# Perceiver layer: self-attention and feed-forward in one block, with the feed-forward started in the self-attention's last tiles

## The chip, the cores and the metric

The kernel runs on one core of a Trainium2 chip. The metric is the device time of one execution in microseconds. The engines named below are TensorE (PE, with its weight loads PEld), VectorE (DVE), ScalarE (ACT), GpSimd (POOL) and SyncE (SP, which here only starts transfers).

## What is computed

One layer on x of 64 sequences of 64 tokens, 256 wide, with a context of 64 x 256 tokens:

```python
x = x + xattn(layernorm(x), ctx, ctx, Wq, bq, Wk, bk, Wv, bv, Wo, bo)   # 16 heads of 16
x = x + attn(layernorm(x), w_qkv, b_qkv, w_out, b_out)                  # causal, 16 heads
x = x + ffn(layernorm(x), w_gate, w_up, w_down)                         # inner width 1024

def ffn(x, w_gate, w_up, w_down):
    gate = silu(bitlinear(x, w_gate))
    up = bitlinear(x, w_up)
    return bitlinear(gate * up, w_down)

def bitlinear(x, w):        # activations rounded to 8 bits by row, weights to -1, 0, 1 times one scale
    return einsum('bsi,oi->bso', act_quant(x), weight_quant(w))
```

`act_quant` scales each token's row by 127 over its largest absolute value, rounds, clips and scales back.

## The kernel before

The 4096 tokens are 32 tiles (NT) of 128 tokens, two sequences each. All of x stays on the chip in `x_all`. The kernel goes over the 32 tiles three times: the cross-attention (to about 570 us), the self-attention (to about 782 us), the feed-forward (to the end). Each engine has its own instruction list, written out by hand in the order in which it works; semaphores (`wait_ge`, `then_inc`) tie the lists together. Nothing is reordered by a planner. Cross-attention and self-attention are one `nc.Block()`; the feed-forward is a second one, and every engine must have reached the end of the first before the second starts.

**The self-attention**, `body2(t)` on each engine:

- TensorE: `pe_scores2(t+1)` (L696 adds the causal mask by a product, L703 the 16 score products), `pe_transpose2(t)` (L714, eight transposes of the probabilities into banks 1 and 2), a projection of k or q of a later pair of tiles (L665, into bank 3), `pe_r2(t)` (L726, transposes of the row factors `rm`), `pe_out2(t-1)` (L750, the output projection), `pe_v2(t+2)` (L684), `pe_xt2(t+5)` (L656), `pe_pv2(t)` (L739, probabilities times v).
- VectorE: `dve_o2(t-1)` (L780), `dve_max2(t+1)` (L758) and `dve_sub2(t+1)` (L763), statistics of a later tile, `dve_y2(t-1)` (L785, the residual addition), `dve_sum2(t+1)` (L768, L772), `dve_xn` of a later tile, `dve_v2(t+2)` (L791).
- ScalarE: `act_v2(t)` (L826, four copies), `act_pt2(t)` (L844, two copies of transposed probabilities), `act_exp2(t+1)` (L838), `act_r2(t)` (L834), the bias copies of k or q (L808, L816), `act_xt2(t+5)`.
- GpSimd: `pool_rm2(t)` (L866), `pool_kbd4(t+2)` (L858, k spread over heads, in `w_all`), `pool_rstd(t+6)` (L511), `pool_xl(t+5)` (L851), `pool_xb2(t+6)`.

The steps wait for each other thus: scores of tile t need kbd4(t) and q; the exponential needs max and sub; pv(t) needs the copies of v, of the transposed probabilities and of `r_sb`; r2(t) needs rm2(t), which needs the row sums; out2(t) needs o2(t), which needs pv(t).

**The seam.** When body2(31) is done on VectorE, `dve_quant_x(0)` makes the third normalisation of tile 0 (mean and variance L391, L393; xn L403; largest value L910; L917, L921), with GpSimd's `pool_rstd3` (L966, L511) between, then comes `dve_o2(31)`, then `dve_quant_x(1)` and `dve_y2(31)`. ScalarE quantises (`act_scale_x`, L1011, into `xq`), TensorE turns `xq` (L1040), ScalarE copies it to `xqT` (L1017). GpSimd makes the factors `fgu` (L991).

**The feed-forward**, per tile: gate and up products (L1053, each two halves of 512 columns, gate into banks 1 and 2, up into 3 and 4), Silu of each gate half on ScalarE (L1026), the product with up on VectorE (`dve_hid`, L934, called hid product here), its largest value (L939), its quantisation on GpSimd (L1003), its transposes (L1064, banks 5 and 6) and copies (L1033), the down product (L1073), the scaling (L957) and the residual addition on GpSimd (L961), and the transfer out from SP's list.

Of the kernel before, what the change touches and what calls it, by code (L numbers as in the profile page):

```python
# [44 lines left out]
def block_kernel(nc, x, ctx_t, wq, bq, wk, bk, wv, bv, wo, bo, w_qkv, b_qk, b_v2, w_out, b_out,  # L45
# [8 lines left out]
    with ctx:  # L54
# [850 lines left out]
        g_ps, u_ps, h_ps = bank[1:3], bank[3:5], bank[5:7]  # L905
        u_both = psum[:, 3:5, :].rearrange("p a b -> p (a b)")
# [15 lines left out]

        def dve_quant_x(v, t):
            dve_mean(v, LN3, t, at(t))
            dve_xn(v, LN3, t, at(t), xs_done)
            dve_absmax_x(v, t)
            dve_scale_x(v, t)
# [90 lines left out]

        def act_silu(a, t, par):
            a.wait_ge(fgu_done, t + 1)  # L1020
            if not isinstance(t, int) or t > 1:
                a.wait_ge(hs_done, t - 1)
            for n in range(2):
                half = slice(n * 512, (n + 1) * 512)
                a.wait_ge(gate_mm, t * 2 + n + 1)
                nc.scalar.activation(hid[par][:, half], g_ps[n], ACT.Silu,  # L1026
                                     scale=fgu[par][:, 0:1]).then_inc(silu_done, 1)
# [14 lines left out]

        def pe_gate_up(pe, t):
            pe.wait_ge(xqt_ev, t + 1)
            for w, ps, sem_ in ((wg_b, g_ps, gate_mm), (wu_b, u_ps, up_mm)):
                for n in range(2):
                    if not isinstance(t, int) or t > 0:
                        if sem_ is gate_mm:
                            pe.wait_ge(silu_done, t * 2 + n - 1)
                        elif n == 0:  # L1050
                            pe.wait_ge(hid_done, t)
                    for k in range(KT):
                        last = nc.tensor.matmul(ps[n], xqT[:, k, :],  # L1053
                                                w[:, k, n * 512:(n + 1) * 512],
                                                start=k == 0, stop=k == KT - 1)
                    last.then_inc(sem_, 1)
# [11 lines left out]
        def pe_down(pe, t):  # L1068
            pe.wait_ge(dn_done, t)
            for k in range(IT):  # L1070
# [9 lines left out]
        with nc.Block() as block:  # L1080
            @block.sync
            def _(sp_):
# [30 lines left out]
                body(NT - 2, 0, ahead2=False)  # L1113

            @block.tensor
            def _(pe):
# [117 lines left out]
                for t in range(NT - 8, NT):  # L1234
                    body2(t, t // 2, t % 4, ahead5=t + 5 < NT, project=t + 3 < NT,
                          ahead2=t + 2 < NT, ahead1=t + 1 < NT)
                pe_xq(pe, 0)
                pe_out2(pe, NT - 1, NT)

            @block.vector  # L1240
            def _(v):
# [112 lines left out]
                def body2(t):  # L1354
# [7 lines left out]
                    if t > 0:  # L1362
                        dve_y2(v, t - 1)
                    if t + 1 < NT:
# [8 lines left out]
                v.wait_ge(xt2_mm, NT)  # L1373
                dve_quant_x(v, 0)
                dve_o2(v, NT - 1)
                dve_quant_x(v, 1)
                dve_y2(v, NT - 1)

            @block.scalar
            def _(a):  # L1380
# [90 lines left out]
                act_scale_x(a, 1)  # L1471

            @block.gpsimd
            def _(p):
# [78 lines left out]
                for t in range(NT):  # L1553
                    body2(t)
                pool_rstd3(p, 0)
                pool_fgu(p, 0, 0)
                pool_rstd3(p, 1)
                pool_fgu(p, 1, 1)

        with nc.Block() as block:
            @block.sync
# [133 lines left out]
```

## Time and profile before

| | us |
|---|---|
| median of three runs | 925.13 (923.7 to 926.21) |
| the profiled execution | 928.29 |
| its span, first to last instruction | 926.5 |

| engine | busy us | share of the span |
|---|---|---|
| TensorE | 881.8 | 95% |
| VectorE | 757.8 | 82% |
| ScalarE | 697.1 | 75% |
| GpSimd | 431.6 | 47% |

The profiled execution is 1.79 us longer than its span. The mean granted clock of TensorE over the span is 0.988 of full speed. Busy shares are means over three stages with different limits, so the stretch around the change has to be read by itself: in a timeline, a row gives the start and the length in us, the engine, the line, what is written from what, and in brackets how long the engine was idle before it and what ended that. Matmul ends are modelled by the profile, starts are not.

### The profile page before, as it was taken

The numbers are of one execution on the slowest core, as the hardware profiler recorded it, in microseconds if no ns is written. First come the engines' busy times: TensorE is split into PE (matmuls) and PEld (weight loads), VectorE is DVE, ScalarE is ACT, GpSimd is POOL, SyncE is SP. The second block draws the span as 40 slices with busy tenths as digits, with TensorE's granted clock in tenths as the row PEclk, the third lists the DMA queues.
The fourth block names the chain that finished last, engine by engine and source line by source line (L and its number), as shares of the span: only waits on it lengthen the run. The fifth ranks groups of instructions, "written<-read, shape, count | busy, mean of one in ns | idle before, by whom it ended". The sixth has DMA issues, their size and how long they took to land. (4 is left out here: it accounts for less than half of the span.)

```text
span 926.5 us, 28280 instructions
## 1 busy us (share of the span) xinstructions
PE 881.8 (95%) x9650; PEld 738.5 (80%) x9666; DVE 757.8 (82%) x1587; ACT 697.1 (75%) x2046; POOL 431.6 (47%) x643
## 2 busy tenths in 40 slices
PE   6999999999999999999999988999999996899997
PEld 5888988888888988988898877878877874566664
DVE  5878778888888888877887776988888885999996
ACT  4777887777777777787777665777777774899996
POOL 3333333333333343334333327676767651677775
PEclk9999999999999999999999989999999997999999
DMA  6222111111111101111111000000000000000101
GB/s 180 94 90 78 40 45 31 40 47 40 33 41 40 45 28 40 45 40 38 36 40 40 23 2 1 2 1 0 1 0 0 1 2 2 20 32 29 34 29 40
DMA packets 31637, 31.86 MB, mean 34 GB/s; under 512 B 3280, under 2 KB 30800, under 8 KB 31568
## 3 DMA queue, kind: packets, MB, share of 16 engines
q1 hardware_dynamic: 30448, 30.47, 10.6%
q10 hardware_dynamic: 1120, 0.59, 0.2%
q8 instruction: 28, 0.46, 0.2%
q14 instruction: 41, 0.34, 0.1%
HBM read 26.86 MB, written 4.19 MB: 34 GB/s over the span
## 5 line engine op out<-in xcount | busy, mean ns | idle before, releaser
L503 ACT ACTIVATE probs<-psum,nmax 128x256 f32<-128x256 f32 x512 | 237.8, 488 | 63.5 <-DVE nmax L460 62.7
L460 DVE TENSOR_REDUCE nmax<-psum 128x2 f32<-128x512 f32 x256 | 159.0, 684 | 24.1 <-PE psum L329 23.4
L342 PE MATMUL psum<-id_sb,probs 128*128 128x128 f32 x1024 | 125.8, 275 | 0.6 <-ACT probs L503 0.5
L511 POOL TENSOR_TENSOR rstd<-vare,minus_half 128x1 f32<-128x1 f32 x96 | 53.1, 553 | 154.5 <-DVE vare L398 152.0
L527 POOL TENSOR_TENSOR cl<-c_sb,ch 128x512 fp32r<-128x512 f32 x64 | 81.6, 1275 | 78.8 <-ACT ch L478 78.8
L342 PEld LDWEIGHTS psum<-id_sb,probs 128*128 128x128 f32 x1024 | 113.9, 141 | 3.6 <-ACT probs L503 3.0
L484 ACT ACTIVATE probsT<-psum 128x512 f32<-128x512 f32 x160 | 89.5, 603 | 32.0 <-PE psum L342 31.8
L503 ACT ACTIVATION_READ_ACCUMULATOR probs<-psum,nmax 128x1 f32 x512 | 112.6, 220 | 0.0
L534 POOL TENSOR_TENSOR rm<-rinv,hm_sb 128x256 f32<-128x256 f32 x64 | 39.7, 621 | 120.8 <-DVE rinv L437 120.8
L329 PE MATMUL psum<-k_sb,qb 32*128 32x256 f32 x1024 | 88.6, 400 | 3.8 <-DVE k_sb L413 1.8
L329 PEld LDWEIGHTS psum<-k_sb,qb 32*128 32x128 f32 x1024 | 62.0, 184 | 15.4 <-issue 10.8
L368 PE MATMUL psum<-probsT,v_sb 128*32 128x128 f32 x2048 | 69.2, 276 | 0.0
L368 PEld LDWEIGHTS psum<-probsT,v_sb 128*32 128x32 f32 x2048 | 52.0, 109 | 21.0 <-issue 20.7
L430 DVE COPY probsT<-psum 128x512 f32<-128x512 f32 x96 | 63.2, 659 | 0.3
L858 POOL TENSOR_TENSOR w_all<-c_sb,qm_sb 128x1024 f32<-128x1024 f32 x32 | 60.6, 1895 | 4.2 <-ACT c_sb L808 4.2
L444 DVE TENSOR_TENSOR o_prod<-psum,r_sb 128x256 f32<-128x256 f32 x64 | 27.1, 423 | 42.5 <-issue 35.0
L1053 PE MATMUL psum<-wb_all,xqT 128*128 128x512 bf16 x240 | 58.4, 385 | 2.9 <-PEq L1080 1.6
L312 PE MATMUL psum<-wvh,ch 128*128 128x256 f32 x256 | 60.2, 317 | 0.0
L297 PE MATMUL psum<-ch,wkh 128*128 128x256 f32 x256 | 56.9, 304 | 2.6 <-DVE wkl L1251 2.0
L838 ACT ACTIVATE w_all<-w_all 128x1024 f32<-128x1024 f32 x32 | 33.8, 1058 | 27.7 <-DVE w_all L763 27.7
L408 DVE TENSOR_TENSOR v_sb<-psum,bv_sb 128x512 f32<-128x512 f32 x64 | 44.0, 687 | 12.2 <-PE psum L312 12.1
L297 PE MATMUL psum<-cl,wkh 128*128 128x256 f32 x256 | 51.7, 283 | 0.0
(139 smaller groups left out, 2334.3 us busy)
## 6 DMA issues: line engine op xcount, KB each, us to landing
c_sb<-in_ctx_t SPq DMA_DIRECT2D x64, 256.0 KB, 2.7
x_sb<-in_x SPq DMA_DIRECT2D x32, 128.0 KB, 2.4
out<-y_sb SPq DMA_DIRECT2D x32, 128.0 KB, 1.7
w_all<-in_w_gate SPq DMA_DIRECT2D x1, 1024.0 KB, 5.1
w_all<-in_w_up SPq DMA_DIRECT2D x1, 1024.0 KB, 5.1
w_all<-in_w_down SPq DMA_DIRECT2D x1, 1024.0 KB, 5.9
wqkv_sb<-in_w_qkv SPq DMA_DIRECT2D x1, 768.0 KB, 4.8
wk_sb<-in_wk ACTq DMA_DIRECT2D x1, 256.0 KB, 3.9
```

Of the source, the lines that this page charges most:

```text
L297: last = nc.tensor.matmul(k_ps[:, m, :], w[:, k, cols], c[s][:, k, :], start=n + k == 0, stop=n == 2 and k == KT - 1)
L312: last = nc.tensor.matmul(v_ps[:, kh, :], c[s][:, k, keys], w[:, k, :], start=n + k == 0, stop=n == 2 and k == KT - 1)
L329: last = nc.tensor.matmul(sp[c][:, m * S:(m + 1) * S], qb[m][rows, 2 * j + s, :, :].rearrange("p h q -> p (h q)"), k_sb[rows, m, :], start ...
L342: last = nc.tensor.transpose(sp[g][:, c:c + P], probs[:, 2 * g + u, kh * P:(kh + 1) * P], id_sb[:])
L368: last = nc.tensor.matmul(op[32 * c:32 * c + 32, m * P:(m + 1) * P], v_sb[s][:, kh, 32 * j:32 * j + 32], probsT[:, 2 * c + m, kh, :], star ...
L430: nc.vector.tensor_copy(probsT[:, 2 * g:2 * g + 2, :, :].rearrange("p a b c -> p (a b c)"), sp[g]).then_inc(pt_dve, 1)
L460: nc.vector.tensor_reduce(nmax[:, 2 * g:2 * g + 2], sp[g].rearrange("p (u s) -> p u s", u=2), AX.X, ALU.max, negate=True).then_inc(max_don ...
L484: nc.scalar.activation(probsT[:, 2 * g:2 * g + 2, :, :].rearrange("p a b c -> p (a b c)"), sp[g], ACT.Copy).then_inc(pt_act, 1)
L503: nc.scalar.activation(probs[:, j, :], sp[g][:, u * S:(u + 1) * S], ACT.Exp, bias=nmax[:, j:j + 1], accum_out=rsum[:, j:j + 1]).then_inc(e ...
L527: nc.gpsimd.tensor_tensor(cl[s][:], c_sb[s][:], ch[s][:].bitcast(F32), ALU.subtract).then_inc(cl_done, 1)
L858: nc.gpsimd.tensor_tensor(kbd4[j][:], kT2[s][:, :, j * P:(j + 1) * P].unsqueeze(2).to_broadcast([P, KT, 4, P]), qm4_sb[:].unsqueeze(1).uns ...
L1053: last = nc.tensor.matmul(ps[n], xqT[:, k, :], w[:, k, n * 512:(n + 1) * 512], start=k == 0, stop=k == KT - 1)
```

## The change

- The second block is gone: each engine's list of the feed-forward follows its list of the self-attention in the same block, SP's too.
- TensorE: the last two tiles of the self-attention are written out, and the transposes of xq(0), the gate product of tile 0 in halves, its up product, the transposes of xq(1) and the gate and up products of tile 1 stand between their steps. The gate product's second half waits until the first bank of transposed probabilities has been copied.
- PSUM: gate halves go to banks 3 and 1, up to banks 4 and 5, the transposes of the hidden values to banks 2 and 6.
- VectorE: the third normalisation of tiles 0, 1 and the mean of tile 2 stand in body2(26) to body2(30), between `dve_y2` and `dve_sum2`; `dve_hid(0)` follows `dve_o2(31)`, and `dve_y2(31)` comes in the first feed-forward tile.
- ScalarE: from tile 27 `act_r2` goes ahead of `act_exp2`; the quantisation of tiles 0 and 1 stands between body2(28) and body2(31); Silu of tile 0 is in two calls, the first inside body2(31) ahead of `act_pt2`, the second behind body2(31).
- GpSimd: from tile 26 `pool_kbd4` goes ahead of `pool_rm2`; `pool_rstd3` and `pool_fgu` of tiles 0 and 1 stand between the last tiles.

The core of the diff:

```diff
-        g_ps, u_ps, h_ps = bank[1:3], bank[3:5], bank[5:7]
-        u_both = psum[:, 3:5, :].rearrange("p a b -> p (a b)")
+        g_ps, u_ps, h_ps = [bank[3], bank[1]], bank[4:6], [bank[2], bank[6]]
+        u_both = s_both
...
+        def act_silu_half(a, t, par, n):
+            half = slice(n * 512, (n + 1) * 512)
+            a.wait_ge(gate_mm, t * 2 + n + 1)
+            nc.scalar.activation(hid[par][:, half], g_ps[n], ACT.Silu,
+                                 scale=fgu[par][:, 0:1]).then_inc(silu_done, 1)
...
         def pe_down(pe, t):
             pe.wait_ge(dn_done, t)
+            if isinstance(t, int) and t == 0:
+
+                pe.wait_ge(y2_ev, NT)
+                pe.wait_ge(xh_done, NT)
...
-                for t in range(NT - 8, NT):
+                for t in range(NT - 8, NT - 2):
                     body2(t, t // 2, t % 4, ahead5=t + 5 < NT, project=t + 3 < NT,
                           ahead2=t + 2 < NT, ahead1=t + 1 < NT)
+
+
+                t = NT - 2
+                pe_scores2(pe, t + 1, t // 2, 1, 1)
+                pe_transpose2(pe, t)
+                pe.wait_ge(v2b_done, NT)
                 pe_xq(pe, 0)
-                pe_out2(pe, NT - 1, NT)
+                pe_r2(pe, t)
+                pe_out2(pe, t - 1, NT)
+                pe_pv2(pe, t)
+                pe.wait_ge(wq_step, 36)
+                pe.wait_ge(kk_ev, NT)
+                pe.wait_ge(qq_ev, NT)
+                pe_gate(pe, 0, 0)
+                t = NT - 1
+                pe.wait_ge(sub_done, NT)
+                pe_up(pe, 0)
+                pe_transpose2(pe, t)
+                pe_r2(pe, t)
+                pe_out2(pe, t - 1, NT)
+                pe.wait_ge(pt2_ev, 2 * NT - 1)
+                pe_gate(pe, 0, 1)
+                pe_xq(pe, 1)
+                pe_pv2(pe, t)
+                pe_out2(pe, t, NT)
+                pe_gate_up(pe, 1)
...
+                    if t == NT - 6:
+                        dve_mean(v, LN3, 0, at(0))
+                    if t == NT - 5:
+                        v.wait_ge(xt2_mm, NT)
+                    if t in (NT - 5, NT - 3):
+                        dve_xn(v, LN3, (t - NT + 5) // 2, at((t - NT + 5) // 2), xs_done)
+                        dve_absmax_x(v, (t - NT + 5) // 2)
+                    if t in (NT - 4, NT - 2):
+                        dve_scale_x(v, (t - NT + 4) // 2)
+                        dve_mean(v, LN3, (t - NT + 6) // 2, at((t - NT + 6) // 2))
                     if t + 1 < NT:
                         dve_sum2(v, t + 1)
...
-                v.wait_ge(xt2_mm, NT)
-                dve_quant_x(v, 0)
                 dve_o2(v, NT - 1)
-                dve_quant_x(v, 1)
-                dve_y2(v, NT - 1)
+                dve_hid(v, 0, 0)
+
+                def body(t, par):
+                    dve_hmax(v, t, par)
+                    dve_unit_h(v, t)
+                    dve_scale_h(v, t)
+                    if t == 0:
+                        dve_y2(v, NT - 1)
...
+                    early = t >= NT - 5
                     act_v2(a, t, t % 2)
+                    if t == NT - 1:
+                        a.wait_ge(fgu_done, 1)
+                        act_silu_half(a, 0, 0, 0)
                     act_pt2(a, t)
+                    if early:
+                        act_r2(a, t)
                     if t + 1 < NT:
                         act_exp2(a, t + 1)
-                    act_r2(a, t)
+                    if not early:
+                        act_r2(a, t)
...
-                for t in range(NT):
+                for t in range(NT - 3):
                     body2(t)
                 act_scale_x(a, 0)
+                body2(NT - 3)
+                body2(NT - 2)
                 act_xqt(a, 0)
                 act_scale_x(a, 1)
+                body2(NT - 1)
+                act_silu_half(a, 0, 0, 1)
...
                 def body2(t):
-                    pool_rm2(p, t)
+                    if t < NT - 6:
+                        pool_rm2(p, t)
                     if t + 2 < NT:
                         n = (t + 2) // 2
                         pool_kbd4(p, t + 2, n, n % 2, t % 2)
+                    if t >= NT - 6:
+                        pool_rm2(p, t)
...
-                for t in range(NT):
+                for t in range(NT - 5):
                     body2(t)
                 pool_rstd3(p, 0)
+                body2(NT - 5)
+                body2(NT - 4)
                 pool_fgu(p, 0, 0)
                 pool_rstd3(p, 1)
+                body2(NT - 3)
+                body2(NT - 2)
                 pool_fgu(p, 1, 1)
...
-        with nc.Block() as block:
...
+                body2(NT - 1)
                 pool_shift3(p, 2)
```

## Rows read from the trace of the kernel before

**Rows 1.** busy us by stretch, PE PEld DVE ACT POOL, granted clock, DMA share, GB/s

```profile
730.00:740.00 10.00, 10.00 (x113) 8.67 (x111) 9.04 (x18) 7.64 (x18) 7.12 (x8) 1.00 0.01 2
...
770.00:775.00 5.00, 4.17 (x46) 3.43 (x46) 1.75 (x3) 3.33 (x9) 0.62 (x1) 0.67 0.00 0
...
800.00:850.00 50.00, 45.82 (x302) 30.48 (x306) 46.35 (x109) 46.77 (x95) 36.99 (x95) 1.00 0.10 33
```

**Rows 2.** timeline, GpSimd and r2 on TensorE, tiles 26 and 27

```profile
742.63 0.62 POOL L866 TENSOR_TENSOR rm<-rinv,ones 128x256 f32<-128x256 f32 x1
...
743.21 1.89 POOL L858 TENSOR_TENSOR w_all<-c_sb,qm_sb 128x1024 f32<-128x1024 f32 x1
...
744.35 0.38 PE L726 MATMUL psum<-id_sb,rm 128*128 128x128 f32 x2
...
747.70 0.73 POOL L851 TENSOR_TENSOR cl<-xnT,ch 128x256 fp32r<-128x256 f32 x1 [2.60 <-ACT ch L800]
...
750.76 0.38 PE L726 MATMUL psum<-id_sb,rm 128*128 128x128 f32 x2
```

**Rows 3.** timeline, TensorE in tile 28, pv of tile 30 last

```profile
753.23 0.39 PE L696 MATMUL psum<-ca_b,id_b 64*128 64x512 bf16 x2
...
754.57 1.10 PE L714 MATMUL psum<-id_sb,w_all 128*128 128x128 f32 x8
...
756.92 0.38 PE L726 MATMUL psum<-id_sb,rm 128*128 128x128 f32 x2
...
758.80 0.65 PE L739 MATMUL psum<-probsT,v 128*32 128x64 f32 x32
...
770.83 0.65 PE L739 MATMUL psum<-probsT,v 128*32 128x64 f32 x32 [1.90 <-ACT r_sb L834]
```

**Rows 4.** timeline, VectorE, y2, sum2 and max2 around tile 28

```profile
758.20 0.42 DVE L785 TENSOR_TENSOR x_all<-psum,x_all 128x256 f32<-128x256 f32 x1 [1.01 <-PE psum L750]
...
758.54 1.21 DVE L768 TENSOR_REDUCE rsum<-w_all 128x16 f32<-128x1024 f32 x1
...
760.87 1.23 DVE L758 TENSOR_REDUCE nmax<-psum 128x16 f32<-128x1024 f32 x1 [0.22 <-PE psum L703]
```

**Rows 5.** timeline, VectorE, third normalisation of tile 0

```profile
775.63 0.42 DVE L391 BATCH_NORM_STATS2 stat<-x_all 128x6 f32<-128x256 f32 x1
...
776.14 0.18 DVE L393 BATCH_NORM_AGGREGATE mv<-stat 128x2 f32<-128x6 f32 x1
...
777.25 0.41 DVE L403 TENSOR_SCALAR xn<-x_all,mv,rstd 128x256 f32<-128x256 f32 x1 [0.93 <-POOL rstd L511]
...
778.15 0.15 DVE L917 TENSOR_SCALAR amaxc<-amax 128x1 f32<-128x1 f32 x1
```

**Rows 6.** timeline, ScalarE, from the last exponential to the first Silu

```profile
769.40 1.06 ACT L838 ACTIVATE w_all<-w_all 128x1024 f32<-128x1024 f32 x1 [0.88 <-DVE w_all L763]
...
771.60 1.31 ACT L826 ACTIVATE v<-v2b 64x128 f32<-64x128 f32 x4 [0.87 <-PE psum L739]
...
772.93 1.08 ACT L844 ACTIVATE probsT<-psum 128x512 f32<-128x512 f32 x2
...
773.90 0.39 ACT L834 ACTIVATE r_sb<-psum 128x256 f32<-128x256 f32 x1
...
778.54 0.51 ACT L1011 ACTIVATE xq<-xn,ascale 128x256 f32<-128x256 f32 x1 [4.25 <-DVE ascale L921]
...
783.77 1.28 ACT L1026 ACT_TABLE_LOAD   x1 [1.55 <-PE psum L1053]
...
785.06 1.27 ACT L1026 ACTIVATE probs<-psum,fgu 128x512 f32<-128x512 f32 x2
```

**Rows 7.** timeline, VectorE, the first two hid products

```profile
786.36 1.28 DVE L934 SCALAR_TENSOR_TENSOR probs<-psum,fgu,probs 128x1024 f32<-128x1024 f32 x1 [3.05 <-ACT probs L1026]
...
790.55 1.28 DVE L934 SCALAR_TENSOR_TENSOR probs<-psum,fgu,probs 128x1024 f32<-128x1024 f32 x1
```

**Rows 8.** timeline, TensorE, transposes of tile 31 at the low clock level

```profile
771.41 1.71 PE L714 MATMUL psum<-id_sb,w_all 128*128 128x128 f32 x8
```

More of the change, by code:

```diff
@@ L921, in dve_scale_x @@
             nc.vector.reciprocal(ascale[:], amaxc[:]).then_inc(aq, 1)
[L923 to L927, printed above, removed]
         def dve_hid(v, t, par):
@@ L1023, in act_silu @@
             for n in range(2):
[L1024 to L1027, printed above, removed]
+                act_silu_half(a, t, par, n)
         def act_ht(a, t):
@@ L1041, in pe_xq, with pe_gate, pe_up @@
             last.then_inc(xqt_mm, 1)
-        def pe_gate_up(pe, t):
[L1044 to L1056, printed above, removed]
+        def pe_gate(pe, t, n):
+            pe.wait_ge(xqt_ev, t + 1)
+            if not isinstance(t, int) or t > 0:
+                pe.wait_ge(silu_done, t * 2 + n - 1)
+            for k in range(KT):
+                last = nc.tensor.matmul(g_ps[n], xqT[:, k, :], wg_b[:, k, n * 512:(n + 1) * 512],
+                                        start=k == 0, stop=k == KT - 1)
+            last.then_inc(gate_mm, 1)
+        def pe_up(pe, t):
+            if not isinstance(t, int) or t > 0:
+                pe.wait_ge(hid_done, t)
+            for n in range(2):
+                for k in range(KT):
+                    last = nc.tensor.matmul(u_ps[n], xqT[:, k, :], wu_b[:, k, n * 512:(n + 1) * 512],
+                                            start=k == 0, stop=k == KT - 1)
+                last.then_inc(up_mm, 1)
+        def pe_gate_up(pe, t):
+            for n in range(2):
+                pe_gate(pe, t, n)
+            pe_up(pe, t)
         def pe_ht(pe, t, par):
@@ L1113, in _ @@
                 body(NT - 2, 0, ahead2=False)
+                with sp_.Fori(0, NT // 2) as n:
+                    for par in range(2):
+                        sp_.wait_ge(fin_done, n * 2 + par + 1)
+                        sp_.dma_start(out_v[bass.ds(n * 2 + par, 1)].rearrange("a p d -> (a p) d"),
+                                      y_sb[par][:]).then_inc(out_done[par], 16)
+                for par in range(2):
+                    sp_.wait_ge(out_done[par], 16 * (NT // 2))
             @block.tensor
@@ L1372, in _ @@
                     body2(t)
-                v.wait_ge(xt2_mm, NT)
-                dve_quant_x(v, 0)
                 dve_o2(v, NT - 1)
-                dve_quant_x(v, 1)
-                dve_y2(v, NT - 1)
+                dve_hid(v, 0, 0)
[5 more added lines that the diff above has]
+                        dve_y2(v, NT - 1)
+                    if t + 2 < NT:
+                        dve_absmax_x(v, t + 2)
+                        dve_scale_x(v, t + 2)
+                    if t + 3 < NT:
+                        dve_mean(v, LN3, t + 3, at(t + 3))
+                    if t + 1 < NT:
+                        dve_hid(v, t + 1, 1 - par)
+                for t in range(NT):
+                    body(t, t % 2)
             @block.scalar
@@ L1465, in body2, with body @@
                         act_xt2(a, t + 5, (t + 5) // 2 % 2, (t + 5) % 2, xq_ps)
-                for t in range(NT):
+                for t in range(NT - 3):
                     body2(t)
                 act_scale_x(a, 0)
+                body2(NT - 3)
+                body2(NT - 2)
                 act_xqt(a, 0)
                 act_scale_x(a, 1)
+                body2(NT - 1)
+                act_silu_half(a, 0, 0, 1)
+                def body(t, par):
+                    if t + 1 < NT:
+                        act_xqt(a, t + 1)
+                    if t > 0:
+                        act_ht(a, t - 1)
+                    if t + 2 < NT:
+                        act_xn3(a, t + 2)
+                    if t + 1 < NT:
+                        act_silu(a, t + 1, 1 - par)
+                    if t + 2 < NT:
+                        act_scale_x(a, t + 2)
+                    if t > 0:
+                        act_down(a, t - 1, 1 - par)
+                for t in range(NT):
+                    body(t, t % 2)
+                act_ht(a, NT - 1)
+                act_down(a, NT - 1, 1)
             @block.gpsimd
```

83 lines of the change are left out of this document (14 added, 69 removed).

## The prediction, made before the changed kernel ran

> **What bounds the kernel now.** I read by stretches first (busy time by window), then the seam between self-attention and feed-forward as a timeline, engine by engine. In the middle of the self-attention TensorE is busy 10.00 of 10 us: it is the bound there, and any stall put on it is paid in full [rows 1]. In 770 to 775 us it has 4.17 us of work at a mean granted clock of 0.67, so the last tile and the seam run partly at the low level, 1.2 GHz [rows 1]. A middle tile of TensorE goes scores (753.23), transposes (754.57), projection, r2 (756.92), then out and v, pv (758.80) [rows 3]. The last tiles have no projection left; there pv waits for ScalarE's r_sb copy, 1.90 us in tile 30 [rows 3]. After that nothing overlaps: the third normalisation of tiles 0 and 1 runs with stats at 775.63 and amaxc at 778.15, only behind it o2 of tile 31, then its output projection and y2, the block's end, gate products, a table load at 783.77, Silu at 785.06 [rows 5, 6]. The first hid product starts at **786.36**, the second at 790.55, and from there a tile takes 4.19 us [rows 7], a rhythm that the chain of waits follows on VectorE and ScalarE to the end. So the change is worth what it moves the first hid product, less what it puts behind it.
>
> **The change part by part.** I walk the new order from tile 26. A start is the later of what the instruction waits for (end + 0.05 to 0.1 us) and the previous start on its engine plus the spacing in the rows.
>
> *Step 1, GpSimd's order in tile 26.* The scores' operand kbd4 (w_all, 1.89 us) now goes ahead of rm2 (0.62 us). GpSimd is free at 742.63, where rm2(26) starts today [rows 2]. New: kbd4(28) 742.63 to 744.50, rm2(26) to 745.12, so r2(26) on TensorE moves from 744.35 to about 745.28 [rows 2]. TensorE has no slack: **+0.93**. The reduction to mean and variance of tile 0 goes in front of sum2(27) on VectorE (stats to mv 0.51, mv 0.18, about 0.7 in all [rows 5]); rm2(27) is late for another reason, next.
>
> *Step 2, GpSimd in tile 27.* xl(31), today at 747.70, follows TensorE to about 748.4; then rstd3(0) (xn waits 0.93 for it today; with mv long done I take 0.8), kbd4(29) 1.89, rm2(27) 0.62 [rows 2, 5]: 748.4 + 0.7 + 0.8 + 1.9 + 0.6 = 752.45. r2(27) comes at 752.6; today 750.76, with step 1 751.69 [rows 2]. Another **+0.91**, 1.84 together.
>
> *Step 3, tile 28.* ScalarE now copies r2 before exp2. In tile 27 that holds exp2(28) to 753.3, k2(15) to 755.1, kbd4(30) to 757.1 and rm2(28) to 757.7; r2(28) is due at 756.92 + 1.84 = 758.76 [rows 3], so it has cover of 1.0 us and costs nothing. VectorE's inserts xn(0) and amax (0.90 from start to start, [rows 5]) put sub2(29)'s end to about 759.6; exp2(29), 1.06 [rows 6], and the two copies of q2 behind it (about 0.8, from the 0.39 of a copy of 128x256) end at 761.44, and scores2(30), which wait for them, start at 761.5, where pv2(28) would have let them start at 761.23: **+0.27**, 2.1 us later than today (758.80 + 0.6).
>
> *Step 4, tile 29.* y2(27) follows r2(28) by 1.28, as 758.20 follows 756.92 [rows 3, 4]: 760.03. Then amaxc and ascale (0.3) and mean(1) (0.7): mv ends at 761.36. GpSimd: rstd3(1) to 762.3, kbd4(31) to 764.2, rm2(29) to 764.8. TensorE is ready for r2(29) at 761.5 + 1.34 + 0.85 = 763.7 and gets it at 764.95: **a stall of 1.26**.
>
> *Step 5, the chain to the last exponential.* y2(28) at 764.95 + 1.28 = 766.2; xn(1) and amax 0.90 and a start: sum2(30) 767.43. From sum2 to max2 it is 2.33 with 0.22 idle today, so 2.11 of work [rows 4], less some overlap: max2(31) 769.46. max2 and sub2 (1.23 each) end at 771.95; exp2(31) starts at **772.0**, today 769.40 [rows 6]. Meanwhile the early copy of r2 takes the wait of pv2(30) away: it runs at 771.0, behind pt2(30), but nothing late hangs on it. TensorE's work from here is short: gate half 0 at 773.45, up, transposes(31), r2(31), out2(30), done at 776.5.
>
> *Step 6, ScalarE sets the rest.* Back to back from 772.0: exp2(31) 0.96, xqT 0.4 (as the copy of 128x256 at 773.90), xq 0.45, v 1.31, table load 1.29, Silu half 0.65, the two probsT copies 0.97, r_sb 0.37 [rows 6]: 6.4 us, so **778.4**. Gate half 1 starts behind the first probsT copy (777.6), its Silu ends at 779.0. pv2(31) 778.45 to 779.1, o2(31) 779.2, hid(0) **779.55**.
>
> *Step 7, behind it.* y2(31) now stands in VectorE's list between the first hid products: +0.35. hid(1) comes at 779.55 + 4.19 + 0.35 = 784.1, today 790.55 [rows 7]. gate and up of tile 1 end near 782.3, ahead of need. The bank changes move no instruction of the later tiles. SP's list joins the first block; its first wait is for a finished tile and nothing is queued behind it that anyone needs sooner: nothing. The block's end goes with the 786.36 and isn't counted again.
>
> *Sum.* 786.36 - 779.55 = 6.8; 6.8 - 0.35 = **6.45 us less**. The span goes from 926.5 to 920.05, the profiled execution from 928.29 to 921.8; the median of the runs, 925.13, to **918.7** (0.70% less). Of the work that the change hides, some 3.1 us are paid back in steps 1, 2 and 4.
>
> *What the rows don't show.* (a) A table load directly behind other work: today ScalarE is idle before it and Silu starts 1.29 us after it [rows 6]. Bounds: nothing more, or once more its own length, 1.3; below nothing is excluded, as the load still stands on the path. I take nothing, since the only row of a load shows no second cost. (b) The clock: with gaps of 1.3, 1.9 and 1.2 us in steps 4 to 6 it may fall as it did at the end of tile 30, behind a gap of 1.90 [rows 3]. The eight transposes at the low level then took 1.71 against 1.10 [rows 3, 8]. Low through the whole tail, gate 0, up, transposes, r2, out2 and gate 1 take some 7 us instead of 3.5; ScalarE's 6.4 us cover most of it and hid(0) comes at about 782.3: 2.7 us lost. Low for one stretch only: 0.8. I take nothing, since TensorE is busier there than today. (c) The spacings, some 25 of them at 0.03 each, mostly of one sign: 0.7 either way.
>
> **The rivals.**
> *A, the clock falls in the tail*: 0.8 to 2.7 us lost, time 919.5 to 921.4. For it: the same gap brought the clock down before. Against: no gap exceeds that one, and a stretch of 10 us is denser.
> *F, the load costs its length twice*, because ScalarE is busy up to it and has to run empty first: Silu half 0, and all behind it, 1.3 later, 6.45 - 1.3 = 5.15 less, 920.0. For it: today's load stood behind 1.55 us of idle time, which would hide that [rows 6]. Against: no row shows it. The Trainium skill, ScalarE: Activation LUTs (What ACT_TABLE_LOAD costs), states such a price, a drain of about 1.38 us on top of 1.283 for each change of set; the trace agrees with the 1.283, and by the page's figures the estimate is 920.1.
> *B, A and F in full*: 6.45 - 2.7 - 1.3 = 2.4 us less, 922.7, within 0.3%.
> *C, GpSimd's new order doesn't reach TensorE.* Matmul ends are modelled; if r2 could be taken later in the tile without loss, steps 1, 2 and 4 fall away: up to 3.1 more, 915.6. Against: TensorE shows 10.00 of 10 [rows 1].
> *D, slower: the clock stays low into the feed-forward.* Its place is the first tiles there; a tile has 4.19 us and TensorE is busy 45.82 of 50 us at the full level [rows 1], 3.84 a tile, so at half the level it needs up to 7.6: 3.4 lost a tile. From two such tiles (6.8) on the gain is gone; three give 925.13 - 6.45 + 10.2 = 928.9. Against: today the seam is emptier and the second hid product already is on the 4.19 rhythm [rows 7].
> *E, the tail doesn't get shorter* because hid(0) waits for something late that I haven't seen, as up(0) behind sub_done: about 925, no change. VectorE's walk speaks against it.
>
> **How the numbers follow.** Forecast (917.4 to 919.5) 0.50, A 0.17, F 0.08, C 0.11, B and E together 0.10, D 0.04. About 0.3% (2.8 us) is what a measurement of this kernel can tell from no change. Faster by more than that: 0.50 + 0.17 + 0.08 + 0.11 = 0.86; within: 0.10; slower: 0.04. The range leaves out D, B, E and a rim: C's end 915.6, A's end 921.4 with 0.7 for the spacings: 915.6 to 922.1.
>
> **What would show it.** Step 1: r2 (the transposes of rm) of tile 26 about 0.9 later, rm behind a 1.89 us operation on GpSimd. Step 2: the same in tile 27, together 1.8. Step 4: TensorE idle 1.3 us ahead of the fourth r2 from then. Step 5: the last exponential at 772.0. Step 6: ScalarE without a gap from there to the last r_sb copy, table load inside it, 6.4 us. Step 7: the first hid product at 779.55, the next 4.5 later, then 4.19. A granted clock below 1 between 772 and 782 is A; more than 1.4 us from the end of the v copies to Silu half 0 is F; a feed-forward tile over 4.3 us more than once or twice is D. A last exponential at 770 or earlier is C. The forecast is wrong in its root if hid(0) isn't where the time is won: if it moves by 6.8 and the end doesn't.

## The result, and the profile of the changed kernel

The changed kernel takes **917.97 us** (median of four runs, 916.78 to 919.01), the kernel before 925.67 in the same comparison (923.7 to 927.62): ratio 0.9913, 95% interval 0.9893 to 0.9933. That is 7.7 us less, where 6.45 were forecast; the predicted time was 918.7. The profiled execution has a span of 915.0 us, 11.5 less than the one of before, and that difference isn't the change's alone (below).

The stretch that the change touches is compared in this way: from the start of pv of tile 25 on TensorE, which both kernels reach with the same work done, to the first and the second hid product.

| | before | changed | difference | forecast |
|---|---|---|---|---|
| pv of tile 25 starts | 740.07 | 736.55 | | |
| from there to the last exponential | 29.33 | 31.39 | +2.06 | +2.6 |
| from the last exponential to the first hid product | 16.96 | 7.32 | -9.64 | -9.41 |
| to the first hid product | 46.29 | 38.71 | **-7.58** | -6.81 |
| to the second | 50.48 | 43.23 | **-7.25** | -6.45 |
| from the second hid product to the end of the span | 135.95 | 135.22 | **-0.73** | 0 |

The page of the changed kernel, its first lines:

```profile
span 915.0 us, 28319 instructions
...
PE 876.1 (96%) x9666; PEld 732.9 (80%) x9666; DVE 758.4 (83%) x1587; ACT 695.8 (76%) x2046; POOL 431.2 (47%) x643
```

The busy times of VectorE, ScalarE and GpSimd are within 1.3 us of before's, TensorE's is 5.7 us less, at a mean granted clock of 0.997 instead of 0.988. So most of the 11.5 us was idle time, not work.

Busy time by stretch, changed kernel (columns as in [rows 1]; the third line is the tail, from the last exponential on):

```profile
730.00:740.00 10.00, 10.00 (x149) 7.92 (x148) 9.63 (x18) 7.76 (x22) 6.67 (x8) 1.00 0.01 2
757.00:762.00 5.00, 4.00 (x65) 2.79 (x61) 4.79 (x8) 3.59 (x11) 3.20 (x5) 1.00 0.00 0
768.00:773.00 5.00, 3.41 (x20) 2.32 (x20) 2.79 (x9) 4.90 (x10) 1.84 (x6) 1.00 0.00 0
800.00:850.00 50.00, 46.63 (x312) 30.99 (x310) 46.90 (x107) 46.91 (x97) 37.37 (x96) 1.00 0.09 31
```

TensorE is full before the change's first step. In 757 to 762 VectorE is the busiest engine, with 4.79 of 5.00 where it had 3.95 for the same tiles in the kernel before (760.52 to 765.52); TensorE, which has no projection left there, has gaps in both kernels (4.00 and 3.81). In the tail ScalarE is (4.90 of 5.00), and the granted clock is 1.00 where the same tile had 0.67 [rows 1].

The row-factor transposes r2 on TensorE, tiles 26, 27, 28, 29, 30, and the first gate product behind them (timeline; answer to [rows 2, 3]):

```profile
741.66 0.44 PE L726 MATMUL psum<-id_sb,rm 128*128 128x128 f32 x2 [0.68 <-POOL rm L866]
...
748.76 0.44 PE L726 MATMUL psum<-id_sb,rm 128*128 128x128 f32 x2 [0.47 <-POOL rm L866]
...
754.99 0.38 PE L726 MATMUL psum<-id_sb,rm 128*128 128x128 f32 x2
...
760.96 0.44 PE L726 MATMUL psum<-id_sb,rm 128*128 128x128 f32 x2 [0.87 <-POOL rm L866]
...
765.98 0.38 PE L726 MATMUL psum<-id_sb,rm 128*128 128x128 f32 x2
...
769.41 0.59 PE L1046 MATMUL psum<-wb_all,xqT 128*128 128x512 bf16 x2 [1.60 <-ACT xqT L1012]
```

Three stalls by GpSimd's rm, in the three tiles that steps 1, 2 and 4 name, and none in tile 28, where step 3 says that there is cover.

ScalarE, from the last exponential on (timeline; answer to [rows 6]):

```profile
767.94 1.06 ACT L838 ACTIVATE w_all<-w_all 128x1024 f32<-128x1024 f32 x1 [1.05 <-DVE w_all L763]
768.90 0.36 ACT L1012 ACTIVATE xqT<-psum 128x256 bf16<-128x256 f32 x1
769.17 0.50 ACT L1006 ACTIVATE xq<-xn,ascale 128x256 f32<-128x256 f32 x1
769.57 1.29 ACT L826 ACTIVATE v<-v2b 64x128 f32<-64x128 f32 x4
770.87 1.28 ACT L1017 ACT_TABLE_LOAD   x1
772.17 0.69 ACT L1017 ACTIVATE probs<-psum,fgu 128x512 f32<-128x512 f32 x1
772.75 1.07 ACT L844 ACTIVATE probsT<-psum 128x512 f32<-128x512 f32 x2
773.71 0.40 ACT L834 ACTIVATE r_sb<-psum 128x256 f32<-128x256 f32 x1
774.04 0.69 ACT L1017 ACTIVATE probs<-psum,fgu 128x512 f32<-128x512 f32 x1
```

No row has an idle time in brackets but the first: ScalarE goes without a gap from 767.94 to 774.73. The load starts as the v copies end and Silu follows its start by 1.30 us.

VectorE, the last o2, the first two hid products and what stands between (timeline; answer to [rows 7]):

```profile
774.91 0.42 DVE L780 TENSOR_TENSOR oT<-psum,r_sb 128x256 f32<-128x256 f32 x1 [1.63 <-PE psum L739]
775.26 1.27 DVE L929 SCALAR_TENSOR_TENSOR probs<-psum,fgu,probs 128x1024 f32<-128x1024 f32 x1
...
778.09 0.42 DVE L785 TENSOR_TENSOR x_all<-psum,x_all 128x256 f32<-128x256 f32 x1
...
779.78 1.28 DVE L929 SCALAR_TENSOR_TENSOR probs<-psum,fgu,probs 128x1024 f32<-128x1024 f32 x1
```

The first hid product waits for o2 on its own engine, o2 for pv, pv for ScalarE's r_sb. The second comes 4.52 us later, all others after it 4.18 to 4.20 but for the last two.

### The profile page after: what moved, and what is told of

It is laid out like the page before. It is cut to its first block, busy times and chain, and to the rows that moved or that the text cites. A ratio compares the mean times of both kernels' runs of the same rounds, so it can differ in the third digit from the quotient of the medians.

```text
span 915.0 us, 28319 instructions
## 1 busy us (share of the span) xinstructions
PE 876.1 (96%) x9666; PEld 732.9 (80%) x9666; DVE 758.4 (83%) x1587; ACT 695.8 (76%) x2046; POOL 431.2 (47%) x643
## 3 DMA queue, kind: packets, MB, share of 16 engines
HBM read 26.86 MB, written 4.19 MB: 34 GB/s over the span
## 4 chain that ended last, share of the span: by engine, by line
PE 76%; ACT 12%; issue 5%; DVE 4%; POOL 2%; DMA 0%; ACTq 0%; POOLq 0%; SPq 0%; DVEq 0%
PE psum L342 11%; PE psum L297 9%; PE psum L329 9%; PE psum L312 9%; PE psum L368 6%; PE psum L665 4%; ACT probs L1017 4%; PE psum L703 3%; PE psum L377 3%; PE psum L714 3%; PE psum L284 3%; ACT probs L503 3%; PE psum L750 2%; PE psum L684 2%; PE psum L350 2%
## 5 line engine op out<-in xcount | busy, mean ns | idle before, releaser
L297 PE MATMUL psum<-ch,wkl 128*128 128x256 f32 x256 | 51.4, 282 | 0.0
```

The lines of the kernel that those rows point to most:

```text
L297: last = nc.tensor.matmul(k_ps[:, m, :], w[:, k, cols], c[s][:, k, :], start=n + k == 0, stop=n == 2 and k == KT - 1)
```

## The experiments

The theory: the gain is the end of a seam in which nothing overlapped, less what GpSimd's new order and VectorE's inserts cost ahead of it, and ScalarE's gapless list sets the first hid product. The rivals: the missing block boundary is most of it; the new order costs nothing; the clock level is most of it; the normalisation is only moved. The first six kernels below have one part of the change undone, shortened or alone. "Stretch" is the time from pv of tile 25 to the first hid product.

**GpSimd's order undone.** `pool_rm2` ahead of `pool_kbd4` in all tiles again:

```diff
-                    if t < NT - 6:
-                        pool_rm2(p, t)
+                    pool_rm2(p, t)
...
-                    if t >= NT - 6:
-                        pool_rm2(p, t)
```

> The changed kernel with GpSimd's order of the self-attention put back: the row factors rm2 ahead of kbd4 in every tile. Measured by the stretch from the pv products of tile 25 to the first hid product: 46.29 before, 38.71 in the changed kernel. Theory (GpSimd's new order stalls TensorE in tiles 26, 27 and 29, by the idle of 0.68, 0.47 and 0.87 ahead of r2, and the chain of tile 28 on is VectorE's): the three idle pieces go, the stretch falls by 1.7 to about 37.0, with the last 0.3 of the 2.0 lost again because VectorE has no idle time left. Rival (the new order was needed, because kbd4 is late for the scores if rm2 waits for VectorE's longer tile): scores wait for kbd4 in tile 29 or 30 and the stretch stays within 0.4 of 38.7 or grows.

The stretch is 36.80 us instead of 38.71: the new order costs **1.9 us** of the gain. Its three stalls are gone and the last exponential is back at 29.48 us behind pv of tile 25 (before: 29.33, changed: 31.39). The median is 916.76 (ratio 0.9908, 0.9881 to 0.9936); 1.9 us is below what the runs separate, the profile's rows carry the verdict.

**Silu in one place.** Both halves behind body2(31):

```diff
-                    if t == NT - 1:
-                        a.wait_ge(fgu_done, 1)
-                        act_silu_half(a, 0, 0, 0)
...
                 body2(NT - 1)
+                a.wait_ge(fgu_done, 1)
+                act_silu_half(a, 0, 0, 0)
```

> The changed kernel with the gate function of tile 0 not split over body2(31): both Silu halves stand behind the r_sb copy of tile 31. Theory (ScalarE's list sets the first hid product and the output step of tile 31 can run beside the table load): v, probsT, r_sb, load, Silu, Silu back to back ends 0.4 earlier, the stretch falls from 38.71 to about 38.35. Rival (the split is worth what it seems: half of Silu and the load hidden ahead of the last transposes' copies): the stretch grows by the 1.3 of the load or by 0.6 of a half.

38.66 against 38.71: the split of the gate function is worth nothing by itself, since it only reorders ScalarE's gapless list. The 0.36 us less that I had expected of the undoing don't come, because now the copies of the transposed probabilities wait for TensorE, on whose list these transposes stand behind gate half 0 and up:

```profile
772.56 1.08 ACT L844 ACTIVATE probsT<-psum 128x512 f32<-128x512 f32 x2 [0.49 <-PE psum L714]
773.53 0.39 ACT L834 ACTIVATE r_sb<-psum 128x256 f32<-128x256 f32 x1
773.94 1.28 ACT L1017 ACT_TABLE_LOAD   x1
775.23 1.27 ACT L1017 ACTIVATE probs<-psum,fgu 128x512 f32<-128x512 f32 x2
```

**One block, nothing else.** The kernel before with the feed-forward's lists put behind the self-attention's, in their old order (the down product of tile 0 also waits for y2 of the last tile, as in the changed kernel):

```diff
                 pe_out2(pe, NT - 1, NT)
+                pe.wait_ge(wq_step, 36)
+                pe_gate_up(pe, 0)
...
-        with nc.Block() as block:
```

> The kernel before with nothing but the two blocks made one: each engine's feed-forward list follows its first list, all orders as before. Theory (the boundary costs what the gate products wait for beyond the end of the last output projection): the stretch falls from 46.29 by about 1.4, to 44.9. Rival (the boundary itself was the seam's main cost): it falls by 3 or more. Second rival (a boundary costs nothing since the chain through y2 ends at the same place): within 0.3 of 46.3.

44.86 against 46.29, **1.43 us**; median 923.99, ratio 0.997 (0.9954 to 0.9986). A real but small part; in 770 to 775 us both profiles have nearly the same granted clock, 0.66 and 0.67. Where it comes from, TensorE in this kernel and in the one before; the gate products stood behind the boundary (`PEq`, TensorE's sequencer) for 1.55 us, and now follow out2:

```profile
779.17 1.91 PE L750 MATMUL psum<-wout_sb,oT 128*128 128x256 f32 x4
781.30 1.83 PE L1053 MATMUL psum<-wb_all,xqT 128*128 128x512 bf16 x7 [0.22 <-issue]
```

```profile
779.58 1.92 PE L750 MATMUL psum<-wout_sb,oT 128*128 128x256 f32 x4
783.05 2.84 PE L1053 MATMUL psum<-wb_all,xqT 128*128 128x512 bf16 x7 [1.55 <-PEq L1080]
```

**The boundary put back** into the changed kernel, between the first gate and up products and the first hid product:

```diff
                 pe_out2(pe, t, NT)
+
+        with nc.Block() as block:
...
                 pe_gate_up(pe, 1)
```

> The changed kernel with a block boundary put back behind the last output projection on TensorE, behind o2(31) on VectorE and behind the second Silu half on ScalarE; the overlapped order of the last tiles is kept. Theory (every engine waits for TensorE's last output projection, which ends at 776.5 in the changed kernel, and about 0.6 more): the first hid product comes 1.8 later, stretch 40.5. Rival (the boundary costs nothing that matters): within 0.3 of 38.71.

40.30 against 38.71, **1.59 us** lost at the seam. Each engine waits there for TensorE, whose out2 of tile 31 (776.26, 1.13 us long) ended at 777.39; ScalarE and VectorE of this kernel:

```profile
777.76 0.38 ACT L1012 ACTIVATE xqT<-psum 128x256 bf16<-128x256 f32 x1 [2.16 <-PEq L1090]
777.82 1.28 DVE L929 SCALAR_TENSOR_TENSOR probs<-psum,fgu,probs 128x1024 f32<-128x1024 f32 x1 [1.61 <-PEq L1090]
```

The median, 921.3 (ratio 0.9956, 0.9939 to 0.9973), is 3.3 above the changed kernel's, more than the 1.59; 0.7 of the rest are in the feed-forward (below), the other part I can't place from the profile.

**r2 behind the exponential again** (`early = False` on ScalarE):

> The changed kernel with ScalarE's copy r_sb behind the exponential in every tile, as before the change. Theory (the early copy lets pv start where TensorE has no more projection): pv of tiles 28, 29 and 30 comes 0.3 to 0.5 later, and v of tile 31, which waits for pv(30), pushes the table load; the stretch from pv of tile 25 to the first hid product grows from 38.71 by 0.5 to 39.2. Rival (the copy is off the path, the tail hangs on the exponentials): within 0.15, or shorter by up to 0.5, since GpSimd's kbd4(30) gets its k earlier in tile 27.

39.34 against 38.71: the earlier copy is worth **0.63**. The last exponential comes as before (31.43), but the r_sb copy of tile 30 now stands behind it, in the list that has no gap, and TensorE's pv of that tile, idle for 1.68 us ahead of it, comes 2.25 us later (32.86 us behind pv of tile 25 instead of 30.61) and holds the v copies too; they start 2.20 us behind the exponential's start instead of 1.63. ScalarE:

```profile
767.60 1.06 ACT L838 ACTIVATE w_all<-w_all 128x1024 f32<-128x1024 f32 x1 [0.87 <-DVE w_all L763]
768.57 0.36 ACT L834 ACTIVATE r_sb<-psum 128x256 f32<-128x256 f32 x1
...
769.80 1.31 ACT L826 ACTIVATE v<-v2b 64x128 f32<-64x128 f32 x4 [0.20 <-PE psum L739]
```

**VectorE's inserts cut to 16 of 256 columns** (the means of tiles 0 to 2, xn and largest value of tiles 0 and 1). This kernel leaves 240 columns of each of these out, so its normalisation of these tiles is not the reference's:

```diff
-                        dve_mean(v, LN3, 0, at(0))
+                        dve_mean(v, LN3, 0, at(0)[:, 0:16])
...
-            nc.vector.tensor_scalar(xn[:], src, mv[:, 0:1], rstd[:, 0:1],
+            nc.vector.tensor_scalar(xn[:, 0:few], src[:, 0:few], mv[:, 0:1], rstd[:, 0:1],
```

> The changed kernel with VectorE's inserts in body2(26) to body2(30) made shorter: statistics, xn and the largest value of tiles 0 and 1 (and the statistics of tile 2) read 16 of 256 columns, so each such operation takes about 0.3 less; the normalisation of these tiles is therefore not the reference's. Theory (of the inserts only what exceeds the wait for the exponential costs: 0.6 in tile 28, 0.35 in tile 29, nothing in 26, 27, 30): the stretch falls by 0.6, from 38.71 to 38.1. Rival 1 (they are all free): within 0.15 of 38.7. Rival 2 (VectorE is the bound from tile 28 on): all 2.1 us that they lose come off, 36.6.

38.14, 0.57 less. A mean takes 0.17 instead of 0.42, an xn 0.28 instead of 0.41, a largest value 0.17 instead of 0.42, so 1.5 us of VectorE's work are gone in all; only 0.57 of that comes off, so the rest lay in waits that VectorE has anyway. All of the 0.57 is there at the last exponential already (30.82 instead of 31.39). It can't be added to the 1.9 of GpSimd's order, with which the inserts share the way to that point: with the order undone and the inserts left whole, the exponential is only 0.15 later than in the kernel before.

Then two kernels that put together what these showed. **Tile 1's normalisation later**, where VectorE waited 2.05 us for TensorE's out2 of tile 30, and with it ScalarE's quantisation of tile 1, which goes behind the second Silu half; with GpSimd's old order:

```diff
+                    if t == NT - 1:
+                        dve_mean(v, LN3, 1, at(1))
+                        dve_xn(v, LN3, 1, at(1), xs_done)
+                        dve_absmax_x(v, 1)
...
-                    if t in (NT - 5, NT - 3):
+                    if t == NT - 5:
```

> GpSimd's old order as in the first experiment, and two more moves: the third normalisation of tile 1 goes behind o2(30) on VectorE, where that engine waited 2.05 us, and ScalarE quantises tile 1 behind the second Silu half (TensorE turns it behind the last output projection). Theory (after GpSimd's order is mended, the tail is one chain scores, max, sub, exponential, sum, and the inserts cover only waits): the last exponential comes 0.3 earlier, ScalarE's list is 0.4 shorter, the stretch falls from 36.80 to 36.1. Rival (VectorE is the bound in tiles 28 and 29, so 1.5 us of inserts taken out of them come off): 34.9.

36.07 us, 0.73 less than with GpSimd's order undone alone (36.80); median 916.24. The last exponential comes at 29.15, slightly ahead of the kernel before and 0.33 ahead of 29.48: that is VectorE's part. From there to the first hid product it is 6.92 instead of 7.32, as ScalarE's gapless list has one operation less: 0.40.

**The same with both Silu halves behind the last r_sb copy and the transposes of tile 31 ahead of gate half 0:**

```diff
                 pe_pv2(pe, t)
+                pe_transpose2(pe, t + 1)
...
                 pe_gate(pe, 0, 0)
                 t = NT - 1
                 pe.wait_ge(sub_done, NT)
                 pe_up(pe, 0)
-                pe_transpose2(pe, t)
```

> All moves together: the one just described, both Silu halves behind the r_sb copy of tile 31, and the transposes of tile 31 on TensorE ahead of the gate product of tile 0. Theory (ScalarE's list from the last exponential: 0.97, xqT 0.27, v 1.3, probsT 0.97, r_sb 0.6 with a short wait for rm, load 1.3, Silu 1.27 = 6.75 instead of 7.32): stretch 36.0. Rival (the unsplit Silu comes later than the output step and costs what it did in the second experiment, where it gained 0.05): 36.1 to 36.4. The rest of the time behind the first hid product is as in the changed kernel.

35.96 us, median 914.7 (914.42 to 915.61), ratio 0.9875 (0.9845 to 0.9904).

**The changed kernel and this one once more, side by side, unedited:**

> The changed kernel once more, unedited, beside the version with all edits on the same chip, to have the two in one comparison. Both theories: the same as before, ratio 0.989 to 0.993 to the kernel before; stretch from pv of tile 25 to the first hid product 38.7 us, to the second 43.2. If the granted clock falls nowhere in the profile, the span is within 1 us of 915.0.

> All edits together, once more, unedited. By the stretch to the first hid product (35.96 against 38.71 us) it should be 2.75 us or 0.3% below the changed kernel on the same chip; the rival, that tile 1's normalisation is only put off and is paid between the first hid products and the next tiles, gives less than 1 us. Stretch again 36.0 and 40.5 us. The three longer hid periods of 4.43 us should be in neither.

918.37 us (ratio 0.9917, 0.9903 to 0.9931) against **914.27 us** (0.9888, 0.9870 to 0.9905). The stretches are 38.58 and 35.96, to the second hid product 43.11 and 40.50, and behind it the two are alike (135.25 and 135.26). So 2.6 us of the 4.1 between the two profiles' spans (916.5 and 912.4) come from the edits; the other 1.5 lie ahead of pv of tile 25 (738.14 and 736.64), where the two kernels are the same. The normalisation put off is not paid later: the second hid product keeps the difference. VectorE of the new best kernel:

```profile
770.20 0.41 DVE L403 TENSOR_SCALAR xn<-x_all,mv,rstd 128x256 f32<-128x256 f32 x1 [0.93 <-POOL rstd L511]
770.64 0.42 DVE L911 TENSOR_REDUCE amax<-xn 128x1 f32<-128x256 f32 x1
...
772.22 0.42 DVE L780 TENSOR_TENSOR oT<-psum,r_sb 128x256 f32<-128x256 f32 x1
772.60 1.28 DVE L929 SCALAR_TENSOR_TENSOR probs<-psum,fgu,probs 128x1024 f32<-128x1024 f32 x1
```

Here o2 of tile 31 waits for nothing but VectorE itself (mv ends at 772.27), while Silu ends at 772.56: ScalarE's list and VectorE's both end at the first hid product, so shortening one of them alone should bring nothing more; no run tried it.

**Two kernels on the feed-forward's long periods.** In the kernel before and in the one with the boundary put back, 3 of the 31 periods between hid products are 4.43 or 4.44 us instead of 4.19; in all one-block kernels none is. VectorE of the kernel before, at the first of them:

```profile
814.08 0.15 DVE L945 TENSOR_SCALAR hmaxc<-hmax 128x1 f32<-128x1 f32 x1
814.51 0.16 DVE L951 RECIPROCAL hscale<-hmaxc 128x1 f32<-128x1 f32 x1 [0.28 <-DVE hmaxc L945]
```

The same row stands at 848.29 and 882.06, each 33.8 us or eight tiles later. I moved VectorE's list by empty instructions, four in the changed kernel and twelve in the kernel before, each where VectorE is idle:

```diff
+                for _ in range(4):
+                    v.drain()
                 dve_o2(v, NT - 1)
```

```diff
                 dve_mean(v, LN3, 2, at(2))
+                for _ in range(12):
+                    v.drain()
                 dve_hid(v, 0, 0)
```

> The changed kernel with four empty instructions (drain) in VectorE's list ahead of o2(31), where VectorE waits 1.63 us for pv anyway; all the work stays. In the kernel before and in the one with two blocks, three of the 31 periods between hid products are 4.43 us and the rest 4.19, and each long one has an idle stretch of 0.28 us on VectorE between two of its own short instructions (hmaxc and hscale), with nothing but its own predecessor named; in every kernel with one block there is none. Counted through VectorE's whole list, the held hscale are number 68 in rows of 128 instructions in both kernels that show it (a feed-forward tile has 16 instructions, eight tiles are 128), and in the one-block kernels hscale falls on 0, 16, 32, 48, 64, 80 ... instead. Theory (the place in the list decides, as where a piece of the list ends that is fetched at once): with four slots more, hscale of the 7th, 15th and 23rd tile is number 68 again, so the three periods of 4.43 us come back, with the 0.28 us row at hscale, and the way from the second hid product to the end of the span is 0.7 us longer, 135.9 instead of 135.2. Rival (the second block itself does it): no long period, 135.2.

> The kernel before, with its second block, and twelve empty instructions (drain) in VectorE's list ahead of the first hid product, where VectorE is idle for 3.05 us; all the work stays. By the theory that the place in the list decides, hscale now falls on number 64 and 80 in rows of 128 as in the one-block kernels, and the three long periods are gone: all 4.19, the way from the second hid product to the end 135.2 us instead of 135.95. By the rival that the second block itself does it, the three periods of 4.43 us stay and the way is 135.9.

Twelve in the kernel before: the three long periods are gone, with the second block still there; from the second hid product (786.78) to the end of the span (922.0) it is 135.2 us instead of 135.95. So the block alone doesn't make them, and the place in VectorE's list has a part. Four in the changed kernel: they don't come back, against what I expected. What comes instead is one longer period at the very end (3.95 instead of 3.62), where hid waits for ScalarE. My count of 128 through the whole list across the two blocks is therefore wrong or not the whole of it, and why the place in the list counts stays open. Each of these kernels has one profile.

**What the second of them shows of the clock.** Its twelve empty instructions stand behind the self-attention, so up to there it is the kernel before. TensorE has the same gap ahead of pv of tile 30, but the transposes of tile 31 behind it take 1.09 us and not 1.71 [rows 3, 8]:

```profile
768.25 0.65 PE L739 MATMUL psum<-probsT,v 128*32 128x64 f32 x32 [1.91 <-ACT r_sb L834]
768.84 1.09 PE L714 MATMUL psum<-id_sb,w_all 128*128 128x128 f32 x8
```

The last exponential comes at 29.34 as before, and the stretch is 45.10 us instead of 46.29. All of the 1.19 between them lies from pv of tile 30 to y2 of tile 30 (3.27 us instead of 4.46), with the granted clock at 1.00 through tile 31 where the profile of before is at 0.50 in 772 to 774. So **1.2 of the 7.58 us** hang on the clock's level in tile 31; against a profile of the old order without that fall the changed kernel gains 6.39. Behind tile 31 the level is low in this run too (0.50 in 776 to 782) and in none of the profiles with the new order, which all have 1.00 from 765 to 785. What that stretch costs isn't separated.

## Why the prediction was right, step by step, and what it missed

The chain of steps held, and its sizes were off in parts that the paragraphs below name. Forecast to the first hid product 6.81 less, measured 7.58; the 0.77 between them are 0.54 ahead of the last exponential (2.06 us later instead of 2.6) and 0.23 behind it (7.32 us instead of 7.55).

- **Bound and seam.** Right: the time was idle time in the seam [rows 5, 6], and it went when the work was spread into the tiles ahead of it. One block alone gave 1.43 of it. The sum counts from 786.36, a row of a profile at the low level in tile 31, and takes the full level for the new order without a term for it: some 1.2 of its 6.8 us are the clock, which another execution of the old lists didn't lose.
- **Steps 1 and 2.** Right in mechanism, too large. Counted from start to start, r2 of tile 26 follows pv of tile 25 by 5.11 us instead of 4.28, so 0.83 later where 0.93 stood, and r2 of tile 27 follows that of tile 26 by 7.10 instead of 6.41 [rows 2], another 0.69 where 0.91 stood: 1.52 and not 1.84. (The idle times in the brackets, 0.68 and 0.47, are smaller, as they count from the modelled end of a product of 0.39 whose followers otherwise start after 0.24.) In tile 26 r2 starts 0.05 behind rm's end where I had reckoned with 0.16; such hundredths, all of one sign, are what the text had under (c).
- **Step 3.** Right: r2 of tile 28 has no stall. From pv of tile 28 to scores of tile 30 it is 0.78 instead of 0.59, so 0.2 where 0.27 stood.
- **Step 4.** Right, too large. r2 of tile 29 follows its transposes by 1.96 us (759.00 to 760.96), in the kernel before by 0.94 (760.73 to 761.67): a stall of 1.02 and not 1.26. The three together are 2.5 us where 3.1 stood. With GpSimd's order undone r2 of tile 29 comes 2.62 earlier (21.79 us behind pv of tile 25 instead of 24.41), and 1.91 of that reach the last exponential; so what the order costs is less than what TensorE stalls.
- **Step 5.** The last exponential is at 767.94, or 771.46 on the time scale of before (pv of tile 25 is 3.52 earlier in the changed kernel's profile); 772.0 was forecast. Wrong was that nothing late hangs on pv of tile 30: the v copies of tile 31 do, as the experiment without the early copy of r2 showed, and the copy is worth 0.63.
- **Step 6.** Right: ScalarE without a gap sets the end, load inside it. To the end of the last r_sb copy (774.11) it is 6.17 us instead of 6.4, to the first hid product 7.32 instead of 7.55.
- **Step 7.** y2 of tile 31 between the hid products costs 4.52 - 4.19 = 0.33, forecast 0.35.
- **What the sum hadn't:** three long periods of the feed-forward, 0.7 us. They are gone with the second block; but twelve empty instructions remove them too, and their cause stays open. That they fell to the change's credit is luck.
- **The bounds (a), (b), (c).** (a) The table load directly behind other work costs 1.30 from its start to Silu, in the changed kernel and with GpSimd's order undone (769.68 to 770.98): no second cost. So **F** is out. The Trainium skill, ScalarE: Activation LUTs (What ACT_TABLE_LOAD costs), states a drain of about 1.38 us on top of the load's 1.283. The 1.283 agrees with the row's 1.28, the drain isn't in the trace of either kernel. (b) The granted clock is 1.00 from 755 to 790: **A** and **D** didn't occur, though TensorE had a gap of 1.60 us before gate half 0, and 2.07 with GpSimd's order undone. In the kernel with one block alone it fell as before:

```profile
770.00:775.00 5.00, 4.56 (x62) 3.62 (x66) 1.88 (x4) 2.93 (x9) 0.62 (x1) 0.66 0.00 0
```

- **C** is out by the three stalls, **E** by the tail's 7.58.

The medians say 7.7 us, the profile from pv of tile 25 to the end 186.43 - 178.45 = 8.0; the interval of the ratio (6.2 to 9.9 us) holds both. The forecast of 6.45 is in it too. Of the 8.0, 0.7 are the long periods and 1.2 the level in tile 31, so how near the medians' 7.7 came to the forecast is in part luck.

## What to carry to other kernels

Where a seam between two stages is empty on every engine, start the next stage in the last tiles of the one before; of what it hides, count every instruction that is put ahead of something that a full engine needs next, as GpSimd's 1.9 us operation here ahead of a 0.6 us one. Put inserted work into the wait that is nearest the end, not into the first one that is found: tile 1's normalisation behind the last exponential instead of two tiles earlier gave 0.7 us (36.07 against 36.80), 0.33 of it on VectorE's way to the last exponential and 0.40 by taking its quantisation out of ScalarE's full list. A split of one operation on an engine that has no gap brought nothing here.

## What the runs showed of the hardware

**The granted clock differs between executions behind the same gap.** Between cross-attention and self-attention TensorE has the same gap in every kernel (2.90 or 2.91 us). TensorE of the kernel before, and the stretch behind the gap:

```profile
550.90 0.77 PE L665 MATMUL psum<-ch,w2h 128*128 128x256 f32 x2 [2.91 <-POOL cl L851]
```

```profile
550.00:556.00 6.00, 5.10 (x24) 5.13 (x25) 2.37 (x8) 2.24 (x9) 1.76 (x2) 0.50 0.01 3
```

The changed kernel's profile has the same gap (549.50, 2.91) and a clock of 1.00 behind it; in the changed kernel's second profile the same stretch has 0.72:

```profile
550.00:556.00 6.00, 6.00 (x74) 5.83 (x77) 3.16 (x10) 3.30 (x9) 3.75 (x4) 1.00 0.01 3
```

```profile
550.00:556.00 6.00, 6.00 (x40) 6.00 (x41) 2.94 (x10) 2.49 (x7) 2.93 (x3) 0.72 0.01 3
```

This lies 190 us ahead of the first changed instruction. From the end of the gap to pv of tile 25 it takes 189.17 us in the kernel before (0.50), 188.28 in the second profile of the changed kernel (0.72) and 187.05 in the first (1.00). That is 2.1 of the 3.5 us by which pv of tile 25 comes earlier in the changed kernel's profile. It is not the change's doing: the kernel before with twelve empty instructions has 1.00 there too, and 186.93 us. Two profiles of the changed kernel differ by 1.5 us in their spans (915.0 and 916.5), nearly all of it ahead of pv of tile 25. So a difference of two spans is to be taken from a common point just ahead of the change. The length of a gap alone doesn't say whether the level falls: behind 1.90 us in tile 30 of the kernel before it was low [rows 3, 8], behind 1.91 us at the same place of the same lists, in the kernel with twelve empty instructions, it stayed full.

**What a second block cost.** At the seam its boundary cost 1.43 and 1.59 us in two pairs of kernels. The two kernels with a second block and no empty instructions also had 0.7 us of long periods far behind it, which an edit of VectorE's list alone removed.
